# Expert outputs accumulated in DRAM in four sums per token, and expert down weights split as 128 and 48 rows

### What does this kernel compute?

```python
x = x + attn0(layernorm(x))        # L0: attention of 16 heads over one k, v head
x = x + ffn0(layernorm(x))         # L0: top-1 of 2 experts, FF 1024
x = x + ssm1(layernorm(x))         # L1: selective scan, 8 states
x = x + moe1(layernorm(x))         # L1: below

def moe1(x):                       # T=2048 tokens, E=64, TOP_K=6, CAP=64, F=176, H=256
    scores = softmax(x @ gate_w.T)
    topk_w, topk_idx = top_k(scores, 6)
    # each expert takes its first 64 (token, k) pairs in token order, the others give 0
    g = silu(einsum('ech,ehf->ecf', buf, w_gate)); u = einsum('ech,ehf->ecf', buf, w_up)
    d = einsum('ecf,efh->ech', g * u, w_down)
    out_exp = where(valid, d[expert, position], 0)          # back to (token, k)
    y = einsum('tkh,tk->th', out_exp.reshape(T, 6, H), topk_w)
    return y + (silu(x @ sh_gate.T) * (x @ sh_up.T)) @ sh_down.T
```

### What does the change do?

Each token gets four sum rows in place of six rows of its own. Expert e of pair p adds its row to sum `2 * (p % 2) + (e % 2)` of the token by an accumulating indirect DMA; so that two additions to one row are never in flight together, the scatter of pair p waits until that of pair p - 2 has landed. The rank of an expert among a token's six (a scan and two more operations) is no longer computed. Clears and final loads go by four rows. Empty slots point to 64 spare rows of the table in place of 512. The down weights of a pair, one transfer of 88 partitions of 4 KB, become one of 128 and one of 48 partitions of 2 KB each; the second transposition and the down matmuls follow.

```diff
 PER_CHUNK = GROUPS // K
 HS_RING = 3
 E, CAP, TOPK, F1 = 64, 64, 6, 176
-FC = F1 // 2
+F_ROWS = [P, F1 - P]
 PAIRS = E // 2
 AHEAD_IN_BIG, AHEAD_IN_FRONT, AHEAD_IN_SCAN = 5, 3, 3
 AHEAD_EARLY = AHEAD_IN_BIG + AHEAD_IN_FRONT
...
 FSH = 2 * F1
 SH_ROWS = [128, 128, FSH - 256]
 XW = D + E
-EMPTY = E * CAP
 PER_TOKEN = 8
-TABLE_ROWS = N + EMPTY // PER_TOKEN
-PART_ROWS = PER_TOKEN * N + EMPTY
+SUMS = 4
+TABLE_ROWS = N + CAP
+PART_ROWS = SUMS * TABLE_ROWS
 YO_RING = 4
 TILES = B * J
 EPS = 1e-5
...
             for n in range(count):
                 at_gu, at_dn = n * pair_size, n * pair_size + 4 * FSH
                 gu1.append(mem[:, at_gu:at_dn].rearrange("p (a f) -> p a f", a=4))
-                dn1.append(mem[0:FC, at_dn:at_dn + 4 * D].rearrange("p (a d) -> p a d", a=4))
+                dn1.append([mem[0:rows, at_dn + c * 2 * D:at_dn + (c + 1) * 2 * D] for c, rows in enumerate(F_ROWS)])
 
         pairs_in(big, AHEAD_IN_BIG)
         pairs_in(front_area, AHEAD_IN_FRONT)
...
             def ssm_exp(b, _):
 
                 for j in range(J):
-                    sp.dma_start(part_of[b * J + j].rearrange("p (r d) -> p r d", r=TOPK),
-                                 zeros[:, 0:D].unsqueeze(1).broadcast_to([P, TOPK, D])).then_inc(parts_clear, 16)
+                    sp.dma_start(part_of[b * J + j].rearrange("p (r d) -> p r d", r=SUMS),
+                                 zeros[:, 0:D].unsqueeze(1).broadcast_to([P, SUMS, D])).then_inc(parts_clear, 16)
 
             def weights(p):
                 if p < AHEAD_IN_BIG:
...
                 else:
                     sp.wait_ge(down1_filled, p - RING + 1)
                 sp.dma_start(gu1[p % RING], wgu1[p, :, :, :]).then_inc(pair_loaded[p % RING], 16)
-                sp.dma_start(dn1[p % RING], wd1[p, :, :, :]).then_inc(pair_loaded[p % RING], 16)
+                for c, rows in enumerate(F_ROWS):
+                    sp.dma_start(dn1[p % RING][c], wd1[p, c * P:c * P + rows, :]).then_inc(pair_loaded[p % RING], 16)
 
             def weights_ahead(b, _):
                 for p in range(AHEAD_EARLY):
...
                                     pattern=[[1, P]], channel_multiplier=-1).then_inc(pool_consts, 1)
             for dst, pattern, base, mult in ((tok_local[:], [[P, J]], 0, 1),
                                              (last_slot[:], [[-P, J]], SLOTS - 1, -1),
-                                             (tok_value[:], [[-PER_TOKEN * L, B], [TOPK - PER_TOKEN * P, J]],
+                                             (tok_value[:], [[-PER_TOKEN * L, B], [-PER_TOKEN * P, J]],
                                               PER_TOKEN * N, -PER_TOKEN),
                                              (tile_thr[:], [[-P, S0]], L, 0),
-                                             (slot_no[:], [[1, CAP]], 0, CAP)):
+                                             (slot_no[:], [[PER_TOKEN, CAP]], 0, 0)):
                 nc.gpsimd.iota(dst, pattern, base=base, channel_multiplier=mult,
                                allow_small_or_imprecise_dtypes=True).then_inc(pool_consts, 1)
             for b in range(B):
                 pool.dma_start(sorted_dram[b].rearrange("(s p) d -> p s d", p=P),
                                zeros[:, 0:D].unsqueeze(1).broadcast_to([P, S0, D])).then_inc(sorted_clear[b], 16)
-            empty_rows = table[N:TABLE_ROWS, :].rearrange("(a p) d -> p a d", p=P)
-            pool.dma_start(empty_rows, zeros[:].unsqueeze(1).broadcast_to(empty_rows.shape)
+            pool.dma_start(table[N:TABLE_ROWS, :], zeros[0:CAP, :]).then_inc(scratch_clear, 16)
+            pool.dma_start(part_rows[SUMS * N:PART_ROWS, :].rearrange("(r p) d -> p r d", p=P),
+                           zeros[:, 0:D].unsqueeze(1).broadcast_to([P, SUMS * CAP // P, D])
                            ).then_inc(scratch_clear, 16)
+            pool.wait_ge(scratch_clear, 32)
+
             def route_slots(b, _):
 
                 wait_apart(pool, passed["pool"], (ln_steps[1], (b + 1) * LN), (route_steps, (b + 1) * RT))
...
 
             for p in range(PAIRS):
                 pool.wait_ge(yo_halves, 2 * (p + 1))
+                if p >= 2:
+                    pool.wait_ge(rows_put[(p - 2) % YO_RING], 16 * ((p - 2) // YO_RING + 1))
                 pool.indirect_dma_start(part_rows, bass.IndirectOffsetOnAxis(idx_put[:, p:p + 1], 0),
-                                        yo[:, p % YO_RING, :], None).then_inc(rows_put[p % YO_RING], 16)
+                                        yo[:, p % YO_RING, :], None, compute_op=ALU.add
+                                        ).then_inc(rows_put[p % YO_RING], 16)
                 if p + ROW_RING < PAIRS:
                     fetch(p + ROW_RING)
 
...
                 mm.then_inc(xg_turned, 1)
 
             def gate_up1(p):
-                pe.wait_ge(pair_loaded[p % RING], 32 * (p // RING + 1))
+                pe.wait_ge(pair_loaded[p % RING], 48 * (p // RING + 1))
                 pe.wait_ge(xgt_ready, p + 1)
                 wait_from_one(pe, h1_ready, p - 1)
                 for k in range(K):
...
             def turn_h1(p):
                 pe.wait_ge(h1_ready, p + 1)
                 wait_from_one(pe, h1t_ready, p)
-                for c in range(2):
-                    mm = pe.transpose(turn_ps[1][0:FC, c * P:(c + 1) * P], h1[:, p % 2, c * FC:(c + 1) * FC], ident[:])
+                for c, rows in enumerate(F_ROWS):
+                    mm = pe.transpose(turn_ps[1][0:rows, c * P:(c + 1) * P], h1[:, p % 2, c * P:c * P + rows], ident[:])
                 mm.then_inc(h1_turned, 1)
 
             def down1(p):
                 par = p % 2
                 pe.wait_ge(h1t_ready, p + 1)
                 wait_from_one(pe, yo_halves, 2 * (p - 1))
-                for c in range(2):
+                for c, rows in enumerate(F_ROWS):
                     for e in range(2):
                         mm = pe.matmul(y_ps[par][e * CAP:(e + 1) * CAP, 0:D],
-                                       h1_t[:, par, c, e * CAP:(e + 1) * CAP], dn1[p % RING][:, e * 2 + c, :],
-                                       start=(c == 0), stop=(c == 1))
+                                       h1_t[0:rows, par, c, e * CAP:(e + 1) * CAP],
+                                       dn1[p % RING][c][:, e * D:(e + 1) * D], start=(c == 0), stop=(c == 1))
                 mm.then_inc(down1_filled, 1)
 
             def pair(p):
...
             down1(PAIRS - 1)
             for i in range(0, TILES, 2):
                 pe.wait_ge(part_loaded[i], 16)
-                for k in range(TOPK):
+                for k in range(SUMS):
                     mm = pe.matmul(sum_ps[i], ident[:], parts[i][:, k * D:(k + 1) * D],
-                                   start=(k == 0), stop=(k == TOPK - 1))
+                                   start=(k == 0), stop=(k == SUMS - 1))
                 mm.then_inc(parts_summed, 1)
 
 
...
                     for c in range(K):
                         ts(d_diag[:, c, :], ident[:], d_col[:, c:c + 1], None, ALU.mult).then_inc(diag_ready, 1)
                     ts(a_col[:], a_col[:], -1.0, None, ALU.mult).then_inc(a_ready, 1)
+                    by_parity = sum_no.rearrange("p (n a) -> p n a", a=2)
+                    for e in range(2):
+                        for a in range(2):
+                            nc.vector.memset(by_parity[e * CAP:(e + 1) * CAP, :, a:a + 1], float(2 * a + e)
+                                             ).then_inc(dve_consts, 1)
 
             def ssm_delta(b, _):
 
...
                     nc.vector.match_replace(out=marked[:, j, :], in_to_replace=top[:, j, :], in_values=sc66[:, j, :],
                                             imm_value=-3.0).then_inc(s, 1)
                 dve.wait_ge(s, b * TOP + 2 * J + 2)
-                ts(chosen[:], marked[:, :, 0:E], -3.0, None, ALU.is_equal).then_inc(s, 1)
-                dve.wait_ge(s, b * TOP + 2 * J + 3)
-                flat = chosen[:].rearrange("p j e -> p (j e)")
-                nc.vector.tensor_tensor_scan(nth[:].rearrange("p j e -> p (j e)"), flat, flat, 0.0, ALU.add, ALU.max
-                                             ).then_inc(s, 1)
-                dve.wait_ge(s, b * TOP + 2 * J + 4)
-                stt(out=nth[:], in0=nth[:], scalar=-1.0, in1=wide(tok_value[:, bass.ds(b * J, J)], E),
-                    op0=ALU.mult, op1=ALU.add).then_inc(s, 1)
-                dve.wait_ge(s, b * TOP + 2 * J + 5)
-                by_half = "p (h q) e -> p h q e"
-                tt(placed.rearrange("p (q h e) -> p h q e", q=2, h=2), nth.rearrange(by_half, h=2),
-                   chosen[:].rearrange(by_half, h=2), ALU.mult).then_inc(s, 1)
+                by_half = placed.rearrange("p (q h e) -> p h q e", q=2, h=2)
+                for h in range(2):
+                    stt(out=by_half[:, h, :, :], in0=marked[:, 2 * h:2 * h + 2, 0:E], scalar=-3.0,
+                        in1=wide(tok_value[:, bass.ds(b * J + 2 * h, 2)], E), op0=ALU.is_equal, op1=ALU.mult).then_inc(s, 1)
 
```

(32 more changed lines are left out.)

### What does the profiler show before the change?

The page is one execution under the profiler, slowest core; times in us unless marked ns, Lnnn a source line. Parts: engine busy times, 40 slices in busy tenths (PEclk is TensorE's granted clock), DMA queues, the critical chain, the costliest instruction groups (busy, mean ns, idle before and its releaser), DMA issues.

```text
span 765.4 us, 7184 instructions
## 1 busy us (share of the span) xinstructions
PE 627.5 (82%) x2257; PEld 347.0 (45%) x2257; DVE 507.1 (66%) x1096; ACT 198.2 (26%) x387; POOL 107.1 (14%) x119
## 2 busy tenths in 40 slices
PE   4869999889997689999898997573865898888485
PEld 2434555536563446555364554321442544433264
DVE  6773767057993669995588998499957254443355
ACT  1111222145421164331542321512101122212100
POOL 3020220300002000020000020000000355553200
PEclk9999999899999699999798998577977799978889
DMA  9910000429000075010460010998350299997397
GB/s 324 373 49 21 27 22 8 123 85 336 1 34 28 0 265 190 9 40 15 183 237 0 2 62 0 326 307 227 93 169 11 69 309 334 311 292 248 127 405 301
DMA packets 46600, 114.20 MB, mean 149 GB/s; under 512 B 5284, under 2 KB 32037, under 8 KB 46053
## 3 DMA queue, kind: packets, MB, share of 16 engines
q1 hardware_dynamic: 38804, 94.74, 36.5%
q0 software_dynamic: 5456, 16.91, 6.9%
q10 hardware_dynamic: 2304, 2.10, 0.8%
HBM read 84.11 MB, written 29.62 MB: 149 GB/s over the span
## 4 chain that ended last, share of the span: by engine, by line
PE 41%; DVE 33%; DMA 12%; issue 6%; ACT 5%; SPq 2%; POOL 1%; DVEq 0%; POOLq 0%; ACTq 0%
DVE scan_area L1198 8%; PE gate_ps L666 6%; PE up_ps L666 5%; DVE scan_area L1201 4%; DVE scan_area L1194 4%; DMA big<-in_wd 4%; PE turn_ps L638 4%; PE turn_ps L617 3%; DMA bc<-part_rows 3%; PE misc_ps L765 3%; DMA front_area<-in_wd 3%; PE gate_ps L794 3%; PE misc_ps L683 3%; DVE sig L1138 2%; PE turn_ps L639 2%
## 5 line engine op out<-in xcount | busy, mean ns | idle before, releaser
L666 PE MATMUL gate_ps<-big,front_area 128*128 x160 | 86.8, 669 | 1.9 <-ACT front_area L847 1.1
L666 PE MATMUL up_ps<-big,front_area 128*128 x160 | 78.3, 613 | 0.0
L716 PE MATMUL ssm_ps<-scan_area,ident 128*128 128x512 f32 x128 | 64.3, 639 | 15.7 <-DVE scan_area L1201 15.7
L1198 DVE TENSOR_TENSOR_SCAN scan_area<-scan_area 128x1024 f32<-128x1024 f32 x32 | 73.3, 2292 | 5.3 <-ACT scan_area L947 1.8
L683 PE MATMUL misc_ps<-big,front_area 128*128 x320 | 72.5, 380 | 0.9 <-ACT front_area L847 0.9
L1138 DVE SCALAR_TENSOR_TENSOR sig<-sig,gate_ps 128x512 f32<-128x512 f32 (+1 forms) x52 | 35.5, 683 | 55.0 <-ACT sig L883 54.8
L683 PEld LDWEIGHTS misc_ps<-big,front_area 128*128 128x128 f32 x320 | 60.6, 190 | 17.6 <-issue 10.3
L883 ACT ACTIVATE sig<-gate_ps 128x512 f32<-128x512 f32 (+1 forms) x52 | 30.9, 594 | 131.7 <-PE up_ps L666 89.7
L666 PEld LDWEIGHTS up_ps<-big,front_area 128*128 128x128 f32 x160 | 32.6, 204 | 43.2 <-issue 43.2
L947 ACT ACTIVATE scan_area<-scan_area,a_col 128x511 f32<-128x511 f32 x64 | 41.9, 712 | 37.1 <-DVE scan_area L1198 35.7
L617 PE MATMUL turn_ps<-ident,front_area 128*128 128x128 f32 x208 | 33.6, 292 | 21.9 <-DVE front_area L1049 9.7
(11 more groups left out here) (205 smaller groups left out, 931.5 us busy)
## 6 DMA issues: line engine op xcount, KB each, us to landing
bc<-bc_dram SPq DMA_DIRECT2D x4, 4096.0 KB, 13.5
part_rows<-zeros SPq DMA_DIRECT2D x16, 768.0 KB, 16.3
big<-in_wgu SPq DMA_DIRECT2D x15, 704.0 KB
front_area<-in_wgu SPq DMA_DIRECT2D x9, 704.0 KB
big<-part_rows SPq DMA_DIRECT2D x8, 768.0 KB, 10.1
big<-in_wd SPq DMA_DIRECT2D x15, 352.0 KB
scan_area<-in_wgu SPq DMA_DIRECT2D x6, 704.0 KB
front_area<-part_rows SPq DMA_DIRECT2D x5, 768.0 KB, 22.1
```

The lines of the kernel that those rows point to most:

```text
L666: mm = pe.matmul(bank[:], xs_t[:, k, j, :], gu0[:, expert_of[b, j], k, g, half * 512:(half + 1) * 512], start=(k == 0), stop=(k == K - 1))
L716: mm = pe.matmul(ssm_ps[:], ident[:], hs[:, g % HS_RING, n, :], start=False, stop=(g % PER_CHUNK == PER_CHUNK - 1 and n == GROUP - 1))
L1198: nc.vector.tensor_tensor_scan(buf.rearrange(flat), d_a[:, g % 2, :, :].rearrange(flat), buf.rearrange(flat), 0.0, ALU.mult, ALU.add).then ...
```

### What were the times without the change?

| What | Value |
|---|---|
| Median of 3 runs | 772.27 us (769.51 to 773.78) |
| The profiled execution | 767.52 us |
| Its span | 765.4 us |
| PE busy | 627.5 us (82%) |
| DVE busy | 507.1 us (66%) |
| ACT busy | 198.2 us (26%) |
| POOL busy | 107.1 us (14%) |
| DMA | 114.20 MB, mean 149 GB/s |
| Chain that ended last | PE 41%, DVE 33%, DMA 12% |

### Did it help?

The edit saved 3.1% of the run time.

| | Before | After |
|---|---|---|
| Median | 773.02 us (769.51 to 774.48, 4 runs) | 748.17 us (747.09 to 750.37, 4 runs) |
| Ratio after / before | | 0.9689, 95% interval 0.9647 to 0.973 |
| Span of the profiled execution | 765.4 us | 745.4 us |
| Pairs begin (first gate block) | 604.5 us | 591.7 us |
| From there to the first final load | 117.9 us | 123.6 us |

The kernel is faster, but not where the work of the pairs is: that part became 5.7 us longer, the part ahead of it 12.8 us shorter and the end 12.9 us shorter, 20.0 us in all between the two traced executions (the medians differ by 24.9 us). In the experiments further runs of the kernel before spread from 760 to 777 us, so stages of traces say more there than totals.

A forecast was written before the change was run, and what follows sets the result against it. PE was taken to pace the routed pairs once weight stalls went, at 3.1 us a pair with the scatters. Savings of 10 (pairs), 10.5 (final loads) and 2 us (additions, ranking), some 22 us, gave 750 us, range 733 to 770.

The forecast's parts named there:

- 10 us less in the expert pairs: Routed expert pairs: 3.1 us a pair, 99 us plus 5 at the ends, 10 us less than before.
- 10.5 us less in the final loads: End of the kernel: loads shrink from 12.6 to 8.4 MB; 4.2 MB at 400 GB/s, 10.5 us, all exposed.
- 2 us less from additions and ranking: One addition per tile and the short scan in the ranking save about 2 us more.
- up to 24 us of stalls: Weight waits in the pairs: with 29.4 MB taking 74 us, below PE's 89, up to 24 us can go.
- Its reason: Early weight transfers: about 200 GB/s at their end, read as the 88-row down transfer using half the engines.
- PE's pace: Routed pairs while weights are in time: PE paces them at 2.78 us a pair, 89 us for 32.
- The step that failed: Scatter waits for the one two pairs earlier; paces the pairs unless that lands within about 5.6 us of its start.
- The cost of the additions on DMA: Each scatter in the pairs also reads its target, 4.2 MB in all: about 10 us of DMA, partly hidden.
- The rival for a slower time: Pairs: scatters land in over 7 us, 3.9 us a pair, 125 us; POOL eats tail's gain: 778 us; slower 0.08.

### Why was the prediction right in its sum and wrong in a part?

The forecast was 750 us, as a sum of 10 us less in the expert pairs, 10.5 us less in the final loads and 2 us less from additions and ranking. Measured were 748.2 us against 773.0. That the total came so near is luck: the pairs were 5.7 us longer and not 10 us shorter, and what made up for it is the part ahead of them, 12.8 us shorter where less than 2 had been forecast.

**The main cause of the gain is the split of the down transfer.** With the split alone and everything else as before the kernel took 750.1 us, 0.980 of the kernel before (0.970 to 0.990), and the stage of the pairs fell from 117.9 to 103.5 us. With the four sums alone it took 766.6 us, 1.001 of before (0.995 to 1.006). Added to the split, the sums took the total from 750.1 to 748.2 us only, which lies within the spread of these runs: their shorter end pays for their longer pairs. The forecast saw in the trace that weights arrived late and that their rate halved at the end of a run of transfers, and said that the split would mend it: right. Of the up to 24 us of stalls that it wanted gone, 14.4 were gained.

**Its reason was only partly right.** It took the 88-row transfer to leave half of the DMA engines idle. They were a third idle at the end of the early weights, but when 80 and 8 rows filled them, the pairs stayed at 118.5 us: packets became slower instead. Rows of 2 KB on the same 88 partitions left them at 117.1 us. With the 128-row transfer cut into 80 and 48 rows, all else as in the split alone, the stage went back up from 103.5 to 111.5 us and the rate of all DMA in the same 40 us from 360 to 325 GB/s (312 before). So the larger part of the gain, 8.0 of 14.4 us, goes with one transfer that covers all 128 partitions, as the gate and up transfers beside it do. That cut also has one transfer more to issue for each pair. The engines were full and their 2 KB packets took 110 ns in place of 95, which points at their rate and not at the issuing; the number of transfers alone wasn't varied. The Trainium skill, "DMA: Bandwidth & Descriptors", section on the descriptor swizzle, says that in a 128-partition transfer each engine writes to one SBUF port of its own; the slower packets of all other cuts agree with engines that meet at ports, but no trace shows a port, so this stays an argument. The Trainium skill, "DMA: Bandwidth & Descriptors", on why a DMA increments its semaphore by 16, says that the number of engines is the largest one up to 16 that divides the rows, which gives 11 for 88 rows and 16 for 80. By that rule, the trace agrees, with DMA busy in 6 or 7 tenths at the end of the early weights with 88 rows and in 9 with 80.

**PE's pace was read from before and changed.** The forecast let TensorE (PE) pace the pairs at 2.78 us. With 128 and 48 rows a pair takes 3.08 us of PE at full clock, at the same columns. That is 9.6 us over 32 pairs, and it is the floor of the stage with the split alone (98.4 us). The records of single matmuls show where the 0.3 us go. With 88 rows the weights for the next matmul are loaded 0.2 to 0.3 us ahead of it, beneath the running ones, also where 88 rows give way to 128. At the two changes between 128 and 48 rows the load starts only with the matmul itself. The step from one start to the next is 0.31 us there in place of 0.22, and the step behind each change is 0.05 us longer, together 0.30 us. What holds the load back wasn't tried.

**The step that failed is the wait for the scatter two pairs earlier.** The forecast let scatters land within 5.6 us and took 3.1 us a pair. They landed in 7.7 to 8.3 us while weights were loading, and about 0.8 us later the next one of the same parity began: 4.4 us a pair from 628 to 663 us. With eight sums per token, so that this wait went, the stage fell from 123.6 to 106.9 us. With writes in place of additions and the wait kept it was 116.6 us; with writes and no such wait 103.5. So the wait costs 13.1 us with writes and 16.7 with additions, and the addition 3.4 us without the wait and 7.0 with it: together 20.1 us, more than the split's 14.4. Each of the four is one traced execution. A part of the wait's cost may be the clock: PE, idle in these waits, was granted its lower level (1.2 GHz) for 3.4 us three times between 638 and 670 us, and not once from 604 to 700 us with eight sums. The cost of the additions on DMA was also too small: 10 us had been said, and scatters and gathers took about 17 us more of all 16 engines.

**The rival for a slower time had the stage right and the total wrong.** It named landings above 7 us, 3.9 us a pair and 125 us, and 778 us in all, as POOL's larger descriptor cost would eat the gain at the end. The stage did take 123.6 us. But the end gained its full 12.9 us, although POOL was busy 19.3 us longer with scatters (50.5 against 31.2 us), so that cost did not show there. The 778 us also don't follow from its terms: 125 us for 114 on top of 772 is 783 without any gain at the end, and 771 with all of it.

**The final loads** were sized rightly: 8.4 in place of 12.6 MB, and the last piece of them on the chain fell from 24.45 to 17.89 us. The end as a whole fell from 43.0 to 30.1 us, 12.9 where 10.5 were said for loads and a part of 2 for the additions.

**The ranking was undersized.** It was given less than 2 us, read as one pass. It runs once in each of four batches and is 1.44 us shorter each time, 5.8 us if all of it counts. With the long ranking put back into the changed kernel, the pairs began at 600.0 in place of 591.7 us and the kernel took 756.6 us. A part of these 8.3 us is the clock: TensorE stood at its lower level (1.2 GHz) for 109.2 us before the pairs with the long ranking and for 99.0 with the short one. Where both had the same time there, the short ranking brought the pairs forward by 4.3 to 5.5 us.

**The rest of the early start goes with the clock and was in no forecast.** The kernel before had 116.1 us at the lower level ahead of the pairs, the changed one 99.0, and among kernels with the same ranking the start moves by about 7 us between these two values. Why they differ isn't shown.

The ledger of the two traces: 12.8 us less ahead of the pairs (about 5 by the ranking, 7 to 8 with the clock), 5.7 more in them (14.4 less by the split, 20.1 more by the adding scatters and their wait), 12.9 less at the end: 20.0 us.

### What carries over to other kernels?

Before a scatter is made to add, work out the pace of the chain that it creates: landing time under the traffic of that stage plus the restart, over the number of scatters allowed in flight. The landing of a lone scatter (2.4 us here as a write, 3.8 adding) says little of the 6.5 to 8.3 us beside a saturated weight stream. And try a weight stream with transfers that cover all 128 partitions in one piece, also where the contraction would split evenly; then read PE's block times again, since unequal pieces cost it 0.3 us a pair here. Before a stage's start is put down to an edit, compare the clock granted up to it.

### What did the runs show of the hardware?

- An adding scatter of 128 rows of 1 KB costs POOL 1578 ns in place of 975, and goes out as 128 packets of 1 KB (108 ns each, 600 to 690 us) in place of 32 of 4 KB (185 ns): 2.3 times the engine time for the same bytes. The Trainium skill, "Collectives: The Full Stack", on why ReduceScatter is half of AllGather, says that an add needs two source reads and gets about half the rate. The ratio here is near that, but the packets have another size too, so no run here shows which of the two made it.
- Filling idle DMA engines hardly raised the rate: with 80 and 8 rows they were busy to the end, and the early weights took 34 us in place of 38 (27 with 128 and 48 rows). The busy share of DMA alone doesn't tell whether a stream is at its best: shares in 640 to 680 us were near full at 301 as at 360 GB/s.
- Down matmuls over 128 and 48 rows took PE 0.30 us a pair more than over 88 and 88 at the same columns and clock: at each change between 128 and 48 rows the weight load wasn't hidden (0.31 us from start to start in place of 0.22). The change from 88 to 128 rows cost nothing (0.22 us).
- The start of the pairs lay at 597.0 to 604.6 us in kernels with the same ranking, in the order of the time that TensorE's clock spent at its lower level before it (99.0 to 116.1 us).
